# Lead-in and tail of a one-layer language-model kernel: weights scaled in other places, values' products in other turns, unread products of ones on TensorE

## What was changed

- Loads: the values' weights and w_q's last half are loaded before the copy of the rows that are kept for the residual, not after it.
- Patch of the rows: the padding half of `patch` is made by ScalarE; VectorE's half waits for it and comes after the first weights' scales.
- Weights: the norms of VALUES and Q_LAST are taken in one round, not two; KEYS's low half is made by GpSimd, not VectorE; Q_LAST's high half is made in the lead, where its squares were.
- ScalarE in the first block: both square roots and both normalisations come before the copies of the transposes.
- TensorE: `keep_warm` runs 26, 8 and 7 products of a 128x128 tile of ones with itself before the first transposes, before the second ones, and after the latents. Nobody reads them.
- Lead: slot -1's jobs (values) are interleaved with head 1's maxima; ten jobs, not eight, use four PSUM banks.
- Tail: the scales of w_out, fc and fast_b are made side by side in four columns; `pr_diag` is made at head 6; the split of `u` is spread over heads 13 and 14; fc's marks begin one head earlier; `u_parts` is cleared after head 0.

```diff
+            WARM = (26, 8, 7)
-            ROUNDS = (slice(KVD, VALUES), slice(VALUES, Q_LAST), slice(Q_LAST, WO))
+            ROUNDS = (slice(KVD, VALUES), slice(VALUES, WO))
...
                     for m in range(KT // 2):
                         sp.wait_ge(rows_in[m], 16)
+                    sp.dma_start(wv_f, w_kvu[:, VALUE_COLS].rearrange("p (k c) -> p k c", c=C)).then_inc(w_in[VALUES], 16)
+                    sp.dma_start(wq_f[:, :, NH * HD // 2:NH * HD], q_cols[:, 1]).then_inc(w_in[Q_LAST], 16)
                     sp.wait_ge(rows_patched, KT // 2)
...
-                    sp.dma_start(wv_f, w_kvu[:, VALUE_COLS].rearrange("p (k c) -> p k c", c=C)).then_inc(w_in[VALUES], 16)
-                    sp.dma_start(wq_f[:, :, NH * HD // 2:NH * HD], q_cols[:, 1]).then_inc(w_in[Q_LAST], 16)
...
                     pool.wait_ge(xn_ready2, NG)
+                    weight_rest(pool, KEYS)
                     weight_rest(pool, Q_FIRST)
...
-                    for m in range(KT // 2):
-                        ins = dve.tensor_scalar(patch[:, m, :], pad_sep[:, 0, :], is_pad[:, m:m + 1], None, ALU.mult)
-                    then(ins)
...
-                            if m == 0:
-                                weight_low(dve, KEYS)
...
                     weight_scales(dve, then, 0)
+                    separators()
                     weight_low(dve, KVD)
...
+                    for m in range(KT // 2):
+                        act.activation(patch[:, m, :], pad_sep[:, 0, :], ACT.Copy,
+                                       scale=odd_kind[:, 1, m:m + 1]).then_inc(pads_placed, 1)
...
                     root(0)
                     normalise(0)
-                    x_high(0)
                     root(1)
                     normalise(1)
+                    x_high(0)
                     x_high(1)
                     fast_weights()
-                    square_sum(act, squares, VALUES)
+                    for m in (VALUES, Q_LAST):
+                        square_sum(act, squares, m)
...
+                    def keep_warm(times, bank):
+                        for _ in range(times):
+                            pe.matmul(ps[:, bank, 0:P], ones[:, :], ones[:, :], start=True, stop=True)
...
                     for g in range(NG):
+                        keep_warm(WARM[g], 5)
                         pe.wait_ge(xn_ready, g + 1)
...
                     norm_sums(pe, 1, NORM_BANK)
+                    keep_warm(WARM[2], 0)
...
-            LEAD_JOBS = 8
+            LEAD_JOBS = 10
-                return n - 4 if n < LEAD_JOBS else n - 2
+                return n - 4 if n < LEAD_JOBS + 2 else n - 2
-            FC_MARKED_AT = range(6, 6 + KH)
+            FC_MARKED_AT = range(5, 5 + KH)
-            U_SPLIT_AT = 13
+            U_SPLIT_AT = (13, 14)
+            PR_DIAG_AT = 6
...
                     weight_high(act, VALUES)
                     job_high(("k", 0, 0))
                     job_high(("k", 0, 1))
-                    square_sum(act, junk, Q_LAST)
+                    weight_high(act, Q_LAST)
                     job_high(("q", 0, 0))
-                    norm_roots(act, 2, S_BANK + 1)
...
-                        if s == 0:
-                            act.wait_ge(winv_ready, 3)
-                            weight_high(act, Q_LAST)
...
-                        then(dve.tensor_single_scalar(pow2[:, WO:WO + 1].bitcast(I32), tops[:, 0:1].bitcast(I32),
-                                                      EXP_BITS, ALU.bitwise_and))
...
+                        then(dve.tensor_tensor(tops[:, :], tops[:, :], top_factors[:, :], ALU.mult))
+                        then(dve.tensor_tensor(small[:, :].bitcast(I32), tops[:, :].bitcast(I32),
+                                               exp_bits[:, 0:1].broadcast_to([P, NT]), ALU.bitwise_and))
+                        then(dve.tensor_tensor(small[:, :], small[:, :], least_tops[:, :], ALU.max))
+                        then(dve.reciprocal(inverse[:, :], small[:, :]))
...
                     score_step(0, MAXIMA)
-                    for st in range(NM):
-                        max_step(1, st)
-                    for job in jobs_of(-1):
-                        job_whole(job)
+                    for st in range(STEPS):
+                        job_part(jobs_of(-1)[st // 2], st % 2)
+                        if st < NM:
+                            max_step(1, st)
```

More of the change, by code:

```diff
@@ L186, in layer_kernel @@
             pad_sep_in = sem("pad_sep_in")
+            kinds_ready = sem("kinds_ready")
+            pads_placed = sem("pads_placed")
             rows_patched = sem("rows_patched")
@@ L282, in weight_rest @@
                 w, high, rest = MATRICES[n]
-                nth = n - Q_FIRST + 1
+                nth = n - KEYS + 1
                 pool.wait_ge(w_hi, n + 1)
@@ L402, in _, with separators @@
                     dve.tensor_scalar(is_pad, back_odd, 0.0, None, ALU.is_equal)
-                    then(dve.tensor_scalar(is_sep, back_odd, -1.0, None, ALU.is_equal))
-                    dve.wait_ge(pad_sep_in, 16)
+                    dve.tensor_scalar(is_sep, back_odd, -1.0, None, ALU.is_equal).then_inc(kinds_ready, 1)
                     dve.wait_ge(consts_set, MEMSETS)
-                    for m in range(KT // 2):
-                        ins = dve.tensor_scalar(patch[:, m, :], pad_sep[:, 0, :], is_pad[:, m:m + 1], None, ALU.mult)
-                    then(ins)
[L409 to L412, removed]
+                    def separators():
+                        dve.wait_ge(pads_placed, KT // 2)
+                        for m in range(KT // 2):
+                            ins = dve.scalar_tensor_tensor(patch[:, m, :], pad_sep[:, 1, :], is_sep[:, m:m + 1],
+                                                           patch[:, m, :], ALU.mult, ALU.add)
+                        then(ins)
                     def statistics(g):
@@ L493, in _ @@
                     norm_roots(act, 0, NORM_BANK)
+                    act.wait_ge(kinds_ready, 1)
+                    act.wait_ge(pad_sep_in, 16)
+                    for m in range(KT // 2):
+                        act.activation(patch[:, m, :], pad_sep[:, 0, :], ACT.Copy,
+                                       scale=odd_kind[:, 1, m:m + 1]).then_inc(pads_placed, 1)
                     def fast_weights():
@@ L644, in layer_kernel @@
             tops = sb(main, "tops", [P, NT], F32)
-            small = sb(main, "small", [P, 4], F32)
+            small = sb(main, "small", [P, NT], F32)
+            inverse = sb(main, "inverse", [P, NT], F32)
+            top_factors = sb(main, "top_factors", [P, NT], F32)
+            least_tops = sb(main, "least_tops", [P, NT], F32)
             S_BANK, M_BANK, O_BANK, J_BANK = 0, 2, 4, 6
@@ L678, in layer_kernel @@
             gaps_set = sem("gaps_set")
+            factors_set = sem("factors_set")
             scales_ready = sem("scales_ready")
@@ L827, in _ @@
                         if s == 1:
-                            sp.wait_ge(w_rest, 2)
+                            sp.wait_ge(w_rest, 3)
                             sp.dma_start(wfc_f[:, :, :], w_fc.rearrange("(k p) n -> p k n", p=P)).then_inc(wfc_in, 16)
@@ L847, in _ @@
                     for n in range(2):
-                        pool.wait_ge(w_rest, 2)
+                        pool.wait_ge(w_rest, 3)
                         pool.wait_ge(one_row_set, 1 + n)
@@ L865, in then @@
                         pool.wait_ge(pool_step, steps[0])
-                    pool.memset(u_parts[:, :, :, :], 0.0).then_inc(gaps_set, 1)
                     def row_scales(rows, width_, nth):
@@ L890, in _ @@
                                                ALU.subtract).then_inc(lo_done, 1)
+                        if h == 1:
+                            for n, (factor, least) in enumerate(((1.0 / W_TOP, 2.0 ** -30 / W_TOP), (0.0, 1.0),
+                                                                 (1.0 * C, 2.0 ** -30), (1.0 / W_TOP, 2.0 ** -30 / W_TOP))):
+                                pool.memset(top_factors[:, n:n + 1], factor).then_inc(factors_set, 1)
+                                pool.memset(least_tops[:, n:n + 1], least).then_inc(factors_set, 1)
+                        if h == 0:
+                            pool.memset(u_parts[:, :, :, :], 0.0).then_inc(gaps_set, 1)
                         if h == PR_SUMMED_AT:
@@ L902, in _ @@
                             mark(fc_marks[:, m, :], wfc_f[:, m, :], KC + m, fc_marked)
-                        if h == U_SPLIT_AT:
-                            pool.wait_ge(gaps_set, 3)
+                        if h == PR_DIAG_AT:
                             for k in range(KC):
@@ L907, in _ @@
                                                    ALU.mult).then_inc(diag_set, 1)
+                        if h == U_SPLIT_AT[0]:
+                            pool.wait_ge(gaps_set, 3)
                             pool.wait_ge(scales_ready, 1)
@@ L914, in _ @@
```

(42 more changed lines are left out.)

## What the kernel has to compute

```python
pos = positions(tokens)                       # distance to the last separator; padding apart
h = table[pos]                                # 4 x 1024 x 256
x = layernorm(h)
kv = (x @ w_kv_down) @ w_kv_up                # rank 128, then keys | values, 16 heads of 64
q = x @ w_q
att = softmax(causal(q @ k.T / 8)); h = h + (att @ v) @ w_out
x = layernorm(h)
hid = bitlinear(x, w_fc) + gate * (x @ v_.T @ fast_b.T @ u.T)
h = h + bitlinear(relu(hid) ** 2, w_proj)     # bitlinear: weights rounded to -1, 0, 1 by each row's mean
```

## The kernel as it stood

| | before |
|---|---|
| time, median of 3 runs | 240.16 us (238.19 to 244.26) |
| the profiled execution's own time | 238.27 us |
| its span, slowest core | 236.4 us |
| TensorE (PE) busy | 176.7 us, 75% |
| VectorE (DVE) busy | 156.6 us, 66% |
| GpSimd (POOL) busy | 132.3 us, 56% |
| ScalarE (ACT) busy | 127.3 us, 54% |

### One profiled run, no edit

How to read it: one execution, slowest core, us unless ns; L and a number is a source line. 1 busy time by engine, 2 the same in 40 slices (tenths; PEclk the granted TensorE clock), 3 DMA queues, 4 the chain that set the end, 5 groups by cost and what they waited for, 6 DMA issues and landing times. The chain is left out here.

```text
span 236.4 us, 5353 instructions; the slowest of 8 cores (231.1 to 236.4 us)
## 1 busy us (share of the span) xinstructions
PE 176.7 (75%) x2017; PEld 124.6 (53%) x2017; DVE 156.6 (66%) x415; ACT 127.3 (54%) x235; POOL 132.3 (56%) x175
## 2 busy tenths in 40 slices
PE   0302468979429799899998989998665988968781
PEld 0302322235216567668686676786554877836561
DVE  5589644687604887888988797788734324585555
ACT  2442547416604566577676775687388533245560
POOL 8820419900393657868878676788389910033450
PEclk9999999558956999999999999999799799999999
DMA  4691642554602598422344233431000000000002
GB/s 92 187 125 23 134 132 56 123 121 105 222 0 46 129 235 219 102 64 67 75 103 100 60 67 81 102 69 34 3 0 4 0 3 4 0 0 0 3 0 89
DMA packets 14541, 17.62 MB, mean 75 GB/s; under 512 B 3618, under 2 KB 10034, under 8 KB 14516
## 3 DMA queue, kind: packets, MB, share of 16 engines
q1 hardware_dynamic: 13604, 16.22, 28.1%
q0 software_dynamic: 320, 1.05, 2.9%
q10 hardware_dynamic: 592, 0.02, 0.2%
HBM read 6.78 MB, written 0.52 MB: 31 GB/s over the span
## 5 line engine op out<-in xcount | busy, mean ns | idle before, releaser
L888 POOL TENSOR_TENSOR prob_lo<-prob 128x448 f16<-128x448 f32 (+1 forms) x80 | 76.4, 966 | 29.5 <-ACT prob L975 29.1
L975 ACT ACTIVATE prob<-ps,coef 128x448 f32<-128x448 f32 (+1 forms) x80 | 59.0, 739 | 46.4 <-PE ps L1221 46.2
L1264 PE MATMUL ps<-v_hi,prob 128*128 128x65 f16 x320 | 40.4, 198 | 9.9 <-POOL prob_lo L888 9.9
L1265 PE MATMUL ps<-v_lo,prob 128*128 128x64 f16 x320 | 40.4, 197 | 0.0
L1264 PEld LDWEIGHTS ps<-v_hi,prob 128*128 128x128 bf16 x320 | 31.4, 100 | 14.6 <-issue 8.2
L1216 PE MATMUL ps<-q,k 128*128 128x512 f16 (+7 forms) x128 | 34.3, 296 | 0.7 <-DMA q<-max_row 0.7
L1267 PE MATMUL ps<-v_hi,prob_lo 128*128 128x65 f16 x256 | 34.2, 197 | 0.0
L1265 PEld LDWEIGHTS ps<-v_lo,prob 128*128 128x128 bf16 x320 | 30.0, 101 | 7.5 <-issue 0.8
L1075 DVE TENSOR_REDUCE part_max<-ps 128x1 f32<-128x512 f32 x32 | 22.0, 687 | 15.1 <-PE ps L1238 14.9
L1221 PE MATMUL ps<-q,k 65*128 65x448 f16 (+6 forms) x112 | 30.0, 281 | 0.0
L1238 PE MATMUL ps<-k,q 128*128 128x512 f16 (+1 forms) x84 | 27.5, 355 | 2.2 <-DVE row_max_all L1080 2.2
(11 more groups left out here) (231 smaller groups left out, 419.2 us busy)
## 6 DMA issues: line engine op xcount, KB each, us to landing
k<-k_pair SPq DMA_DIRECT2D x48, 128.0 KB, 2.4
q<-q_pair SPq DMA_DIRECT2D x48, 64.0 KB, 2.0
wq_f<-L_attn_w_q SPq DMA_DIRECT2D x2, 512.0 KB, 6.9
wpr_f<-L_ffn_w_proj SPq DMA_DIRECT2D x1, 1024.0 KB, 6.2
wfc_f<-L_ffn_w_fc SPq DMA_DIRECT2D x1, 1024.0 KB, 8.7
wo_f<-L_attn_w_out SPq DMA_DIRECT2D x1, 1024.0 KB, 6.8
wk_f<-L_attn_w_kv_up SPq DMA_DIRECT2D x1, 512.0 KB, 6.5
resid<-emb SPq DMA_DIRECT2D x4, 128.0 KB, 2.7
```

The source lines that it names most:

```text
L888: pool.tensor_tensor(prob_lo[:, h % 2, span], prob[:, h % 2, span], prob[:, h % 2, :].bitcast(BF16)[:, 2 * span.start + 1:2 * span.stop:2] ...
L975: act.activation(prob[:, h % 2, g_at[g]:g_at[g] + g_width[g]], ps[:, S_BANK + n % 2, 0:g_width[g]], ACT.Exp, bias=coef[:, BIAS:BIAS + 1], ...
L1264: pe.matmul(dst, p_hi, v_hi[:, par, kt, a, :], start=(kt == 0), stop=False)
L1265: pe.matmul(dst[:, 0:HD], p_hi, v_lo[:, par, kt, a, :], start=False, stop=False)
```

## Expected

TensorE was taken as nearly full from about 75 to 160 us, gains lying in the holes around it. Terms 7 + 2.5 + 3.5 + 1 + 1.5 + 2.5 = 18 us off 238.2 gave 220, stated as 221 us, range 215 to 228.

## On the chip

Faster: a run takes 8.1% less time than it did.

| | before | after |
|---|---|---|
| time, median | 240.51 us (238.19 to 244.26, 4 runs) | 220.71 us (219.26 to 222.74, 4 runs) |
| ratio, with its 95% interval | | 0.9186 (0.9053 to 0.932) |
| profiled execution: its own time, span of the slowest core | 238.27, 236.4 us | 222.0, 220.2 us |
| span of the median core (profiled execution) | 233.4 us | 215.0 us |
| PE, DVE, ACT, POOL busy | 176.7, 156.6, 127.3, 132.3 us | 182.2, 153.2, 127.8, 135.7 us |

The kernel is 8.1% faster; the forecast of 221 us, with a range of 215 to 228, held. In some executions the cores of one die show a lower granted clock and take longer (in the profiled one of before cores 0 to 3, at 0.935 against 0.951); the ratios and the "median core" leave such executions out, the medians of times don't.

What follows compares the result with a forecast made beforehand.

Steps and rivals of the forecast that it cites:

- The hole behind slot 0: TensorE's idle stretch 62.75 to 70.00 before head 0's products with the values: about 7 us, plus 2.5 us of slow clock.
- The opening: Before the second block: keys' remainder and half of the patch leave VectorE's queue, later ScalarE squares take some back; 1.5 us net.
- The lead: Before the first score: values' products spread between head 1's maxima fill pauses left by VectorE's reductions; 3 to 4 us.
- 1 us for the clock: Before the first score: unread products of ones meant to lift TensorE's half clock; only 1 us counted.
- The end: Last heads: scales' chain loses about eight steps of 0.2 us, u's split no longer blocks prob_lo; 2.5 us together.
- The slow side: 41 products of ones in TensorE's order find no pause, keep no clock: add 15 us, 246 us; slower given 0.02.

## Review

### Why the total was forecast well, and two of its terms were not

The main cause of the 19.8 us (240.51 to 220.71 us, ratio 0.9186, 0.9053 to 0.932), good for about half of them, is one misplaced piece of work. ScalarE scaled w_q's last half at the end of slot 0, and GpSimd, which is served in order, could not begin head 0's low halves of the exponentials before it had taken that matrix's remainder. On the slowest core TensorE waited 6.8 us for them in two pieces (5.6 and 1.2 us) and then ran at half clock (24 products in 70 to 74 us; after, 59). With that one line put back into the changed kernel, it took 231.69 us, and the median core (the middle of the eight spans) 10.5 us more; slot 1, from head 1's row of maxima to head 2's, went from 6.6 to 16.5 us. The rest of the gain is the end of the pipeline (7.3 us) and small parts of the start.

Step by step:

- **The hole behind slot 0, with the half clock behind it, 9.5 us: right.** Slot 1 shrank by 9.2 us on the median core, though 1.4 us of that goes with the products of ones (slot 1 took 8.0 us without them). The idle stretch from 62.75 to 70.00 us was two waits with six products between them, which changes the size little. Done alone in the kernel before, the early scaling took slot 1 from 15.8 to 7.0 us, although the kernel then gained only 5.5 us on the median core: VectorE's scales for that matrix, moved ahead of head 0's maxima, ran beside GpSimd's work and cost 4.1 us in the lead.
- **The opening, 1.5 us for work taken out of VectorE's queue: the size came out, the mechanism is not shown.** The second block starts at 33.7 us, not 35.3, and no run takes this part alone. The start varies between executions too: 33.6 to 34.9 us in six kernels with the new first block, 35.3 and 36.7 us in two with the old one.
- **The lead, 3.5 us for the values' products moved among head 1's maxima and 1 us for the clock: wrong, 0.9 us.** This is the step that failed. The first score did come 5.2 us sooner (49.84, not 55.06), but head 1's maxima then share VectorE with the values' low halves, and VectorE is busy for nine tenths of the time from 46 to 58 us. I had priced TensorE's queue and not asked what would end the wait next; that it is VectorE is read from this share and not tried. Nor was the first score of before at half clock, as I had said: it took 0.38 us, and the clock in 54 to 58 us was 0.88. With the products put back behind the maxima, head 2's row came at the same distance from the block's start, 26.9 us. The products of ones are the part of the lead that does bring something: without them it was 29.5 us, 2.6 us more than with them, where I had said 1 us; 1.4 of it shows in slot 1, the rest ahead of head 1's row, where the lead without them took 21.3 us, no less than the 20.9 of before.
- **The end, 2.5 us: right in kind, a third of the size.** From head 14's row to the end it gained 7.3 us. I took GpSimd's part from one entry of 3.1 us in TensorE's waits, and counted the chain of scales as eight steps, 1.6 us. Two other waits stood there, for fc's marks (1.8 us) and for the maxima behind the chain of scales (2.2 us), and pauses could cost clock as well: 0.61 in the window behind one with GpSimd's old placement, 1.00 in all windows of that core after. With the chain put back, head 14's row to head 15's took 9.4 us in place of 7.2 on the four cores that kept full clock, and 10.9 to 11.1 us on the four that did not. In the median GpSimd's placement put back cost 3.5 us, the chain of scales put back 3.0 us.
- **The slow side, 15 us for 41 products of ones at 0.36 us: it did not come.** The first 26 took 7.95 us from 12.43 on, 0.31 us each, and the first transposes, which had to wait for the rows, started at 21.16; the second block starts at 33.7 us with the ones and at 33.6 without them. They fell into a pause.

So the total was right because two terms missed in opposite directions, the lead by 3.6 us too much and the end by 4.8 us too little. That these nearly cancelled is luck. The sum of the terms was 18 us; the median core gained 18.4 between the two profiled executions.

One new wait ate part of the gain in the slowest core. Core 1 spans 220.2 us where the median core spans 215.0. Its timeline after:

```profile
83.57 0.38 PE L1228 MATMUL ps<-q,k 128*128 128x512 f16 x1 [2.86 <-DMA q<-max_row]
...
85.50 0.61 PE L1250 MATMUL ps<-k,q 128*128 128x512 f16 x1 [0.90 <-DMA q<-q_pair]
```

and the windows around it:

```profile
82.00:86.00 4.00, 1.53 (x8) 0.63 (x9) 0.33 (x1) 0.78 (x1) 2.09 (x3) 0.83 0.56 133
86.00:90.00 4.00, 4.00 (x29) 2.15 (x28) 1.91 (x5) 1.48 (x3) 1.03 (x2) 0.50 0.02 6
```

The slots now follow each other faster while w_fc and w_out are loaded, 1 MB each. On this core in 60 to 80 us after, the issues read

```profile
wo_f<-L_attn_w_out SPq DMA_DIRECT2D x1, 1024.0 KB, 10.2
k<-k_pair SPq DMA_DIRECT2D x7, 128.0 KB, 6.0
q<-q_pair SPq DMA_DIRECT2D x9, 64.0 KB, 3.8
```

(KB each, median us from issue to landing), where over the whole page they land in 2.4 and 2.0 us. The row of maxima came late, TensorE paused, and the clock fell to 0.50. From head 4's row to head 5's it took 12.2 us there and 7.7 to 8.0 us on the seven other cores. In the kernel before, core 1 waited for a row of maxima too, but only 0.72 us, at 88.84 us. On no other core did TensorE wait longer than 2.1 us for a load of the heads' rows. That the large loads are the reason was not tried by moving them.

### What to carry to other kernels

When an engine that is served in order idles long and then has a queue, look at what heads the queue: one matrix prepared a slot too late held back every head's work behind it, for 10 us with the clock's share. Price a moved piece of work by the engine that will be the limit once it has moved; the products that filled TensorE's pauses bought nothing, and VectorE, busy for nine tenths of that time, had the next full queue. At the end of a pipeline list every wait of the bottleneck, not the largest, and add what the clock may lose behind each: here waits of 3.1, 2.2 and 1.8 us shrank to 1.0, 0.8 and nothing, and the stretch gained 7.3 us.

### What the runs showed of the hardware

- Unread products of ones changed where the half clock fell more than they ended it. The first eight transposes took 1.09 us behind them and 1.97 us without them (slowest core after; core 0 without the ones). Yet the latents' products that follow at 28 us began 0.43 us apart without them on all eight cores, and with them on six; on the two others (cores 2 and 6) all twelve came 0.21 to 0.22 us apart, and core 6, granted full clock from the first record up to 209 us, had the shortest span, 212.0 us. In TensorE: Matmul & The Clock Gate (section "What's actually happening"), the Trainium skill gives two levels of the clock, 1.2 and 2.4 GHz. These traces agree: products of 512 columns came 0.43 us apart at the one and 0.21 to 0.22 us at the other.
- The granted clock in the windows was 1.00 in 26:30 of the kernel before, while the first of its latents' products, from 28.93 on, were also 0.43 us apart: early in a trace, read the spacing of products beside the granted clock.
- An operation of VectorE on a single column took 1.65 us, not 0.15, beside a GpSimd operation (core 0 of the kernel before with only the early scaling put in). In SBUF — State Buffer (section "SBUF: two separate sides"), the Trainium skill says that a VectorE operation with two inputs in SBUF and a GpSimd operation that reads SBUF share a pair of ports, which one of them holds to its end. The trace agrees: L252 ended at 46.82 and GpSimd's L287 at 46.80, and L262 at 48.79, halfway through two copies that took 3.93 us together from 46.86 on.
- The start of the second block varied by core from 32.6 to 38.4 us within one execution of the changed kernel; a slowest core's time carries that too. On the core that started it last ScalarE waited 4.5 us for its first weights, on the one that started it first 2.0 us; what made the rest of the difference was not looked into.
